# A graph layer: edge loads in two parts, squares on ScalarE, and a re-ordered sorting turn

## What was changed

The four edge loads (destination, source, type, weight) are each issued as two transfers, of 112 rows and of 13. In the normalisation the squares move from VectorE to ScalarE, in two halves, with VectorE's subtract and sum in halves too; the ReLU is joined with the last multiplication. In a sorting turn the product with the ranks comes ahead of the next turn's bucket compare, and the first of the five payload products stands between the reduce and the clamp. The slot sums are made for the first bucket, and then, after three row compares, for the others; the row loads no longer wait for them.

```diff
+    HALVES = ((0, J // 2), (J // 2, J))
+    ROWS = ((0, S - S % 16), (S - S % 16, S))
...
-                sp.dma_start(chk[0:S, 0:SE], dst_supers).then_inc(s_chk, 16)
+                for a, e in ROWS:
+                    sp.dma_start(chk[a:e, 0:SE], dst_supers[a:e, :]).then_inc(s_chk, 16)
...
-                sp.dma_start(srcs[0:S, :].bitcast(I32), src_supers).then_inc(s_edges, 16)
-                sp.dma_start(types[0:S, :], et_supers).then_inc(s_edges, 16)
-                sp.dma_start(w_rows_in[0:S, :], edge_weight.rearrange("(s c) -> s c", c=SE)).then_inc(s_wrows, 16)
+                for a, e in ROWS:
+                    sp.dma_start(srcs[a:e, :].bitcast(I32), src_supers[a:e, :]).then_inc(s_edges, 16)
+                for a, e in ROWS:
+                    sp.dma_start(types[a:e, :], et_supers[a:e, :]).then_inc(s_edges, 16)
+                for a, e in ROWS:
+                    sp.dma_start(w_rows_in[a:e, :], edge_weight.rearrange("(s c) -> s c", c=SE)[a:e, :]).then_inc(s_wrows, 16)
...
-                    sp.wait_ge(s_wsum, 1)
...
+            def squares(n):
+                for h, (a, e) in enumerate(HALVES):
+                    act.wait_ge(s_var, 3 * n + h + 1)
+                    nc.scalar.square(sq[:, a:e, :], hn[:, a:e, :]).then_inc(s_std, 1)
...
+                if q == 0:
+                    squares(0)
                 if q == 1:
                     deviation(0)
...
+            squares(1)
             deviation(1)
...
-                steps.done(nc.vector.tensor_tensor(hn[:], xn[:], bc(stat[:, 1, :]), ALU.subtract))
-                steps.done(nc.vector.tensor_tensor(sq, hn[:], hn[:], ALU.mult))
-                steps.done(nc.vector.tensor_reduce(stat[:, 0, :], sq, AX_X, ALU.add))
+                for a, e in HALVES:
+                    nc.vector.tensor_tensor(hn[:, a:e, :], xn[:, a:e, :], stat[:, 1, a:e].unsqueeze(2).broadcast_to([P, e - a, F]), ALU.subtract).then_inc(s_var, 1)
+                for a, e in HALVES:
+                    dve.wait_ge(s_std, 3 * n + 1 + (a > 0))
+                    steps.done(nc.vector.tensor_reduce(stat[:, 0, a:e], sq[:, a:e, :], AX_X, ALU.add))
...
-                steps.done(nc.vector.tensor_tensor(hn[:], hn[:], bc(stat[:, 3, :]), ALU.mult))
-                nc.vector.tensor_scalar(hn[:], hn[:], 0.0, None, ALU.max).then_inc(s_h1 if n else s_h0, 1)
+                nc.vector.scalar_tensor_tensor(out=hn[:], in0=hn[:], scalar=0.0, in1=bc(stat[:, 3, :]), op0=ALU.max, op1=ALU.mult).then_inc(s_h1 if n else s_h0, 1)
...
             def list_turn(i, after):
+                dve.wait_ge(s_cumc, i + (1 + ONE))
+                nc.vector.tensor_tensor(picks, bucket_hot[:, i.b, :, :], cum_sb, ALU.mult).then_inc(s_picked, 1)
                 if after is not None:
                     bucket_hots(after)
-                dve.wait_ge(s_cumc, i + (1 + ONE))
-                nc.vector.tensor_tensor(picks, bucket_hot[:, i.b, :, :], cum_sb, ALU.mult).then_inc(s_picked, 1)
                 dve.wait_ge(s_picked, i + (1 + ONE))
...
                     nc.vector.tensor_reduce(rank, picks, AX_X, ALU.add).then_inc(s_ranked, 1)
+                dve.wait_ge(s_permuted, i + ONE)
+                if after is not None:
+                    payload_hot(after, 0)
                 dve.wait_ge(s_ranked, i * 2 + 1)
-                dve.wait_ge(s_permuted, i + ONE)
                 nc.vector.tensor_scalar(rank_now[:], rank.unsqueeze(2).broadcast_to([P, TS, 2]), 0.0, None, ALU.max).then_inc(s_ranked, 1)
...
                 if after is not None:
-                    payload_hots(after)
+                    for j in range(1, PAYS - 1):
+                        payload_hot(after, j)
+                    payload_hot(after, PAYS - 1).then_inc(s_payhot, 1)
...
-                lots.done(nc.vector.tensor_tensor(w_slots[:], pays[:, :, :, 1], pays[:, :, :, 2], ALU.add))
-                lots.done(nc.vector.tensor_tensor(w_slots[:], w_slots[:], pays[:, :, :, 3], ALU.add))
...
-                dve.sem_inc(s_wsum, 1)
-                slot_windows(0, 0)
-                slot_windows(0, 1)
-                slot_windows(0, 2)
+                for a, e in ((0, 1), (1, NB)):
+                    lots.done(nc.vector.tensor_tensor(w_slots[:, a:e, :], pays[:, a:e, :, 1], pays[:, a:e, :, 2], ALU.add))
+                    lots.done(nc.vector.tensor_tensor(w_slots[:, a:e, :], w_slots[:, a:e, :], pays[:, a:e, :, 3], ALU.add))
+                    dve.sem_inc(s_wsum, 1)
+                    if a == 0:
+                        slot_windows(0, 0)
+                        slot_windows(0, 1)
+                        slot_windows(0, 2)
```

More of the change, by code:

```diff
@@ L882, in _ @@
             count_from_one(act, s_cast, s_out, s_hT, s_npc, s_zsb, s_r, s_wcopied, s_base, s_kept2, s_lapc, s_lapo, s_cumc, s_dsto)
+            def squares(n):
+                for h, (a, e) in enumerate(HALVES):
+                    act.wait_ge(s_var, 3 * n + h + 1)
+                    nc.scalar.square(sq[:, a:e, :], hn[:, a:e, :]).then_inc(s_std, 1)
             def deviation(n):
-                act.wait_ge(s_var, n + 1)
+                act.wait_ge(s_var, 3 * n + 3)
                 nc.scalar.activation(stat[:, 2, :], stat[:, 1, :], ACT.Sqrt).then_inc(s_std, 1)
@@ L907, in edge_turn @@
                         "p (t f) -> p t f", f=M1)[:, :, 0:width]).then_inc(s_out, 1)
-            act.wait_ge(s_edges, 32)
+            act.wait_ge(s_edges, 64)
             act.sem_inc(s_agate, 1)
@@ L1077, in _ @@
                 values(0, 1)
+                act.wait_ge(s_wsum, 2)
                 with act.Fori(0, NB - 1) as k:
@@ L1150, in _ @@
                 elif q == 3:
-                    pe.wait_ge(s_wrows, 16)
+                    pe.wait_ge(s_wrows, 32)
                 else:
@@ L1487, in layer_norm @@
                 steps.done(nc.vector.tensor_scalar(stat[:, 1, :], stat[:, 0, :], 1.0 / F, None, ALU.mult))
-                steps.done(nc.vector.tensor_tensor(hn[:], xn[:], bc(stat[:, 1, :]), ALU.subtract))
-                steps.done(nc.vector.tensor_tensor(sq, hn[:], hn[:], ALU.mult))
-                steps.done(nc.vector.tensor_reduce(stat[:, 0, :], sq, AX_X, ALU.add))
+                for a, e in HALVES:
[3 more added lines that the diff above has]
+                    steps.done(nc.vector.tensor_reduce(stat[:, 0, a:e], sq[:, a:e, :], AX_X, ALU.add))
                 nc.vector.tensor_scalar(stat[:, 1, :], stat[:, 0, :], 1.0 / F, EPS, ALU.mult, ALU.add).then_inc(s_var, 1)
-                dve.wait_ge(s_std, n + 1)
+                dve.wait_ge(s_std, 3 * n + 3)
                 steps.done(nc.vector.reciprocal(stat[:, 3, :], stat[:, 2, :]))
-                steps.done(nc.vector.tensor_tensor(hn[:], hn[:], bc(stat[:, 3, :]), ALU.mult))
-                nc.vector.tensor_scalar(hn[:], hn[:], 0.0, None, ALU.max).then_inc(s_h1 if n else s_h0, 1)
+                nc.vector.scalar_tensor_tensor(out=hn[:], in0=hn[:], scalar=0.0, in1=bc(stat[:, 3, :]), op0=ALU.max, op1=ALU.mult).then_inc(s_h1 if n else s_h0, 1)
             nc.vector.memset(zero_row[:], 0.0).then_inc(s_general, 1)
@@ L1504, in _ @@
             dve.wait_ge(s_chk0, 3)
-            dve.wait_ge(s_chk, 16 * 3)
+            dve.wait_ge(s_chk, 16 * 4)
             nc.vector.tensor_scalar(first_neg[0:S, :], chk[0:S, 0:1], -1.0, None, ALU.mult).then_inc(s_chk0, 1)
@@ L1603, in bucket_hots, with payload_hot @@
                                         ALU.is_equal).then_inc(s_hot, 1)
[L1605 to L1612, removed]
+            def payload_hot(i, j):
+                if j == 0:
+                    dve.wait_ge(s_hot, i + 1)
+                return nc.vector.tensor_tensor(pay_hot[:, i.b, :, j, :].rearrange("p t (b c) -> p t b c", c=2),
+                                               bucket_hot[:, i.b, :, :].rearrange("p t (b c) -> p t b c", c=2),
+                                               list_now[:, i.b, j, :, :].unsqueeze(2).broadcast_to([P, TS, NBP // 2, 2]), ALU.mult)
             def list_turn(i, after):
+                dve.wait_ge(s_cumc, i + (1 + ONE))
+                nc.vector.tensor_tensor(picks, bucket_hot[:, i.b, :, :], cum_sb, ALU.mult).then_inc(s_picked, 1)
                 if after is not None:
                     bucket_hots(after)
-                dve.wait_ge(s_cumc, i + (1 + ONE))
-                nc.vector.tensor_tensor(picks, bucket_hot[:, i.b, :, :], cum_sb, ALU.mult).then_inc(s_picked, 1)
                 dve.wait_ge(s_picked, i + (1 + ONE))
@@ L1630, in list_turn @@
                 if after is not None:
-                    payload_hots(after)
+                    for j in range(1, PAYS - 1):
+                        payload_hot(after, j)
+                    payload_hot(after, PAYS - 1).then_inc(s_payhot, 1)
             dve.sem_inc(s_lists, 1)
             bucket_hots(Turn(0))
-            payload_hots(Turn(0))
+            for j in range(PAYS - 1):
+                payload_hot(Turn(0), j)
+            payload_hot(Turn(0), PAYS - 1).then_inc(s_payhot, 1)
```

(2 more changed lines are left out.)

## The computation

```python
h = jnp.maximum(_layernorm(x, axis=-1), 0.0)
x = x + laplacian(h, edge_weight, src, dst)      # segment_sum(w * (h[dst] - h[src]), src)
h = jnp.maximum(_layernorm(x, axis=-1), 0.0)
# relational layer: messages by edge type (86 types, 16 bases), weighted by
# tanh(relu(attention)), summed by dst, plus the self loop of the last source, ReLU
x = x + relational(h, weights, src, dst, edge_type_86)
# _layernorm: (x - mean) / sqrt(var + 1e-5)
```

## Baseline

| what | before |
|---|---|
| time, median of 3 (us) | 6438.85 (6438.81 to 6441.04) |
| the profiled execution: time, span (us) | 6441.65, 6439.6 |
| busy: PE, VectorE, ScalarE, GpSimd (us) | 4280.6, 4392.9, 1522.2, 2989.2 |
| VectorE's wait ahead of the first reciprocal (us) | 15.33 |
| sorting stage, 107 to 1003 us: VectorE busy (us of 896) | 863.53 |
| slot sums, two operations (us) | 4.85 + 4.84 |
| bucket stage, 1030 to 2405 us: VectorE busy (us of 1375) | 1373.76 |
| second norm, product of the squares (us) | 3.43 |
| chain that ended last: GpSimd, VectorE, issue | 43%, 27%, 26% |

### Its profile

One profiled execution on the slowest core, in us unless ns is written; L12 is line 12 of the kernel. 1 busy time (PEld: TensorE's weight loads), 2 busy tenths in 40 slices (PEclk: granted clock), 3 DMA queues, 4 the chain that ended last, 5 costly groups with the idle time before them and its releaser, 6 DMA issues.

```text
span 6439.6 us, 157246 instructions
## 1 busy us (share of the span) xinstructions
PE 4280.6 (66%) x60498; PEld 3166.0 (49%) x60498; DVE 4392.9 (68%) x6044; ACT 1522.2 (24%) x6643; POOL 2989.2 (46%) x3143
## 2 busy tenths in 40 slices
PE   3776766888888875666666666666666666666665
PEld 3666665666666663444444444444444444444443
DVE  7999999999999995555555555555555555555554
ACT  3222225666666650000000000000000000000000
POOL 0000000000000005777777777777777777777775
PEclk8888888999999995666666666666666666666666
DMA  3000002233332321000000000000001000000001
GB/s 98 5 5 5 5 5 87 107 107 111 108 108 107 111 94 47 15 14 14 14 14 14 15 14 14 14 14 14 14 14 15 14 14 14 14 14 14 14 15 32
DMA packets 217841, 236.95 MB, mean 37 GB/s; under 512 B 138074, under 2 KB 188123, under 8 KB 216273
## 3 DMA queue, kind: packets, MB, share of 16 engines
q1 hardware_dynamic: 117795, 184.96, 8.7%
q0 software_dynamic: 100000, 51.40, 5.4%
HBM read 218.16 MB, written 17.95 MB: 37 GB/s over the span
## 4 chain that ended last, share of the span: by engine, by line
POOL 43%; DVE 27%; issue 26%; PE 2%; DMA 1%; DVEq 1%; ACT 0%; SPq 0%; POOLq 0%; ACTq 0%
POOL rows_x L829 43%; DVE node_hot L1741 7%; DVE hot_space L1609 5%; DVE ranks_of L1622 2%; DVE value L1725 2%; DVE at_slot L1718 2%; DVE value L1732 2%; DVE sq_space L1725 1%; DVE sq_space L1618 1%; DVE sq_space L1600 1%; DVE sq_space L1732 1%; DMA selectors<-in_edge_type_dram 1%; DVE rank_now L1625 0%; PE bank L1361 0%; DVE hot_space L1627 0%
## 5 line engine op out<-in xcount | busy, mean ns | idle before, releaser
L829 POOL DMA_INDIRECT rows_x<-h,idx x3125 | 2983.8, 955 | 1005.2 <-issue 995.3
L1297 PE MATMUL bank<-key_rows,ident 125*128 125x512 bf16 x1750 | 917.8, 551 | 691.2 <-DVE at_dst L1765 580.7
L1787 DVE TENSOR_TENSOR pair<-rows_x,bank 128x330 f32<-128x330 f32 x375 | 165.2, 442 | 1764.8 <-PE bank L1311 933.3
L853 POOL MEMSET rows_x<- 128x50 f32 x1 | 0.2, 186 | 2405.1 <-DMA lap_rows<-lap_out 2405.1
L1741 DVE TENSOR_TENSOR node_hot<-node_no,node_now 128x2436 bf16<-128x2436 bf16 (+1 forms) x648 | 1045.0, 1616 | 0.0
L1297 PEld LDWEIGHTS bank<-key_rows,ident 125*128 (+1 forms) x1750 | 220.3, 131 | 1379.6 <-DVE at_dst L1765 929.1
L1324 PE MATMUL bank<-coef_at,rows_x 128*32 128x119 f32 x6250 | 368.6, 404 | 711.4 <-DVE coef_at L1809 711.4
L1324 PEld LDWEIGHTS bank<-coef_at,rows_x 128*32 128x32 f32 x6250 | 317.4, 171 | 733.9 <-issue 731.0
L1270 PE MATMUL bank<-node_hot,value 128*99 128x348 bf16 x2988 | 521.7, 315 | 153.2 <-DVE node_hot L1741 153.2
L1765 DVE TENSOR_SCALAR at_type<-bank,part 86x512 bf16<-86x512 f32 x875 | 559.2, 684 | 83.1 <-PE bank L1297 61.1
L1057 ACT COPY z_sb<-bank 128x476 f32<-128x476 f32 x250 | 134.3, 537 | 2036.3 <-PE bank L1324 2036.3
(11 more groups left out here) (200 smaller groups left out, 5695.2 us busy)
## 6 DMA issues: line engine op xcount, KB each, us to landing
at_slot<-slot_rows SPq DMA_DIRECT2D x180, 672.0 KB, 3.9
rows_x<-h,idx POOLq DMA_INDIRECT x3125, 2.4
at_slot<-slot_rows SPq DMA_DIRECT2D x36, 640.0 KB, 3.8
h<-hn SPq DMA_DIRECT2D x2, 1568.0 KB, 10.0
u_window<-u_parts SPq DMA_DIRECT2D x125, 24.8 KB, 1.7
windows<-h_parts SPq DMA_DIRECT2D x125, 24.0 KB, 1.7
u_parts<-u_parts_sb SPq DMA_DIRECT2D x1, 2425.5 KB, 7.6
h_parts<-windows SPq DMA_DIRECT2D x1, 2352.0 KB, 7.6
```

Of the source, the lines that this page charges most:

```text
L829: nc.gpsimd.indirect_dma_start(rows_x[:, i.b, t, 0:F], None, h1_dram, bass.IndirectOffsetOnAxis(ap=idx[:, i.b, t:t + 1], axis=0)).then_inc ...
L1297: nc.tensor.matmul(spread_ps[n % 2][0:rows, 0:e - a], ident16[0:S, i.ds()].broadcast_to([S, rows]), key_rows[0:S, q, a:e], start=True, sto ...
```

## Timing with the edit

Faster: a run takes 1.1% less time than it did.

The kernel takes 6367.27 us after the change (median of 4, 6365.08 to 6371.52) against 6439.94 us before (6438.81 to 6441.76): a ratio of 0.9887, 95% interval 0.9876 to 0.9899, or 72.7 us less. The profiled execution of after took 6368.02 us.

The account below looks back on a forecast made before the run. The prediction took VectorE to bound the kernel where the change acts, except at the start, which waits for loads and ScalarE. Sorting 47, start 17, second norm 5 and slot sums 2 made 71 us: 6368 us, range 6352 to 6388.

Parts of the forecast that it names:

- sorting stage: Sorting turns: filling VectorE's two late starts gains about 0.22 + 0.16 us a turn, 47 us over 124 turns.
- the product freeing its sums sooner: Sorting turn, rival: TensorE and ScalarE limit it, so the swap alone gives about 48 us, 6392 us; no chance given.
- The prediction's slack: Sorting turn: other engines keep some 2 us, sums coming about 4.1 us after the bucket compare started, over 6 available.
- the way to slower: Sorting turn: later PE and ScalarE work costs 1 us a turn, 125 us, giving 6540 us; chance of slower 0.02.
- The start: Before sorting: earlier loads end VectorE's wait 15.5 us sooner, the fused ReLU saves 1.8 us; 17 us in all.
- the landing: Start: three split edge loads land near 30 us, not at 47, so ScalarE starts 17 us earlier.
- The first norm: Start: squares ahead of the root on ScalarE cost about 2 us; the fused ReLU saves 1.8 us.
- The second norm: Second norm: VectorE drops a 3.43 us product for overlapping squares, and a 1.79 us ReLU; gain 5 us.
- the slot sums: Slot sums: 9.7 us move behind the first row loads but stay ahead of the first values; gain only 2 us.
- the second layer: Second layer: bound by the gathers on GpSimd and untouched by the change; no gain was listed.

## Afterwards

### Why the prediction was right, and where its terms were off

**The main cause.** Of the 73.6 us that the two traces differ by, 49.7 lie in the sorting stage of 125 turns, and the re-ordered turn alone, on the kernel before, gave 49.1 us. VectorE limits that stage. Before, its operations there were nearly back to back, so that a busy share of 96% hid the loss: three of the ten of a turn (the reduce behind the product, the clamp behind the reduce, the slot compare behind the clamp) stood directly behind the operation whose result they read, and began 0.04 to 0.14 us after it had ended, while independent neighbours begin 0.08 us before the end of the one ahead. With the next turn's bucket compare put between product and reduce, and one of its payload products between reduce and clamp, a turn takes 6.7 us instead of 7.1. In the stage VectorE's idle time fell by 26.4 us, from 32.5 to 6.1 us, and the overlap grew by 23.3 us: together the whole 49.7. The prediction read this from the start times and put 0.38 us a turn, 47 us; measured were 0.40. One place alone (between product and reduce) was priced at 0.22 us a turn, 27 us, and gave 28.7. That run also rules out that the gain comes from the product freeing its sums sooner for TensorE and ScalarE: its product stands first in the turn as in the whole change, yet it gains 20.4 us less than both moves. What in the chip makes an operation start late behind the one that it reads, the semaphore or the data, no run separates.

The prediction's slack, some 2 us for TensorE and ScalarE, was read from one turn, whose sums came 4.1 us after its bucket compare had started; the turn ahead of that one took 5.0. After the change the slack is 2.07 us in many turns and 0.94 us in the tightest. It sufficed, so the way to slower that the prediction feared, turns that wait for TensorE and ScalarE, did not come, but there was less room than forecast.

The Trainium skill, in its page "VectorE: DVE Perf Modes", section "The DRAIN you can't avoid", says of eight copies, with a semaphore after each or only after the last, that "the semaphore costs nothing extra here". In this kernel the reduce, which waits for the product just ahead, started 0.76 us after the product's start, and an independent operation in that place 0.54 us after it, so here the measurement decides.

**The start: right in kind, too large by 2.5 us.** The prediction had the sources and types land near 30 us, 17 us earlier than before, and the start gain 17 us; they landed at 33.04, 14.2 us earlier, and the start gained 14.5. The mis-sized term is the landing, which the prediction took from the busy share (0.3 for loads of 125 rows, 0.8 to 0.9 for the node load, which moved at 234 to 335 GB/s) without a rate: with the engines busy throughout, the mean from 8 to 36 us was only 231 GB/s, 1.75 times the 132 of before, and some slices of 0.7 us had 110 to 183. These dips come some 7 us apart, about as long as one load of 1.6 MB takes at that mean, so the short pieces of 13 rows may be behind them; that was not tested. (The sum of this step is loose too: 17 us less 2 is 15, not 15.5; with the 1.8 us of the ReLU either rounds to 17.) The rest of that step held: with the split loads alone the reciprocal came 15.1 us earlier and the kernel took 14.6 us less, so ScalarE's chain behind these loads, not VectorE's behind the destinations (which came only 4.6 us earlier), sets the start.

The Trainium skill, page "DMA: Bandwidth & Descriptors", section "Why a DMA increments its semaphore by 16 and not by 1", has a transfer run on the largest number of engines, up to 16, that divides its slowest dimension; by that rule it is 5 for 125 rows and 16 for 112. The trace agrees: a busy share of 0.31 to 0.32 before, from 10 to 50 us, which is 5 of 16 engines, and 0.9 or more in most slices after.

**The first norm: the squares cost what the ReLU gives.** The prediction took 2 us for the squares ahead of the root and 1.8 us for the ReLU. With only the norms and the slot sums changed, the root came 2.6 us later in ScalarE's chain, the stretch behind the reciprocal was 1.8 us shorter, and the first bucket compare did not move (106.72 us, 106.61 before), though ScalarE had begun 0.66 us earlier. In the whole change the squares cost ScalarE's chain 2.1 us against the split loads alone (21.06 us from the first table load to the root, not 18.99). There VectorE idles ahead of ScalarE, and work handed to ScalarE lies on the path.

**The second norm as forecast, the slot sums 1 us better.** The second norm was to gain 5 us and gained 5.2: there ScalarE is idle, and its squares of one half run beside VectorE's subtract of the other. The slot sums were to gain only 2 us of the 9.7 that moved, since they still stand in VectorE's order before the first values; the trace has them end at 960.97 and the values start at 961.12, and the stretch up to the first node compare is 3.1 us shorter, of which 0.3 come before the sums.

**The sum** of 71 us came within 2 us of the 72.7 in part by luck: in the traces, whose spans differ by 73.6 us, the sorting turn gave 2.7 us more than forecast, the sums 1 us more and the second layer 0.8 us that no term named, against 2.5 us less at the start. The sum is better than its terms.

### What to carry to other kernels

On an engine that looks full, compare start times, not busy times: here an operation that reads the one just ahead began late, an independent one early, and a turn repeated 125 times paid the difference each time. Move an operation of the next turn into the place, and check first, in several turns, how long the other engines' results have been ready. The third such place, ahead of the slot compare, is still open: by its 4.3 us of idle time and the usual overlap of 0.08 us a turn it is worth some 14 us, an estimate that no run tried.

Work moved to a second engine paid only where that engine had nothing on the path to do: the same squares gained 3 us in the second norm and cost 2 to 3 us in the first. And look at the busy share of the DMA engines before thinking about bytes: with 125 rows in one load it was 0.32, with 112 and 13 rows nearly full.

### What the runs showed of the hardware that was not expected

At a busy share of 0.31 to 0.32 of 16 engines, five of them, the loads moved 132 GB/s, 26 GB/s an engine; with nearly all 16 busy the mean was 231 GB/s, 14 an engine. A busy share three times as high gave 1.75 times the rate.

In the bucket stage VectorE's recorded times drift without the time changing. The group of node compares, busy time and mean ns of one:

```profile
L1760 DVE TENSOR_TENSOR node_hot<-node_no,node_now 128x2436 bf16<-128x2436 bf16 (+1 forms) x648 | 1017.4, 1573 | 0.0
```

Before, the same 648 operations had 1045.0 us and 1616 ns. The stage took 1372.29 us before and 1372.04 after, and VectorE was busy for all of it in both (1372.15 and 1372.04 us, overlaps counted once). So these 27.6 us are longer records that overlap more, and not time: within the stage of before they grow from 1.42 us to 1.83, while two node compares with one other operation between them start 2.13 us apart both at 1039.70 and at 2384.63 us.
